# Sparse graph-attention layer: adjacency loads behind the first gathers, projection in two parts, scale and shift beside single searches, another order for tile 0's sum and for the end

## The edit

The SP queue issues adjacency loads 4 and 5 only when step 0's edge gathers have landed. Six query pairs instead of four are projected before the loop, and the rest are spread otherwise. In a group's first step the attention projection of four tiles is cut in two on TensorE, with the next step's lists between the halves, and VectorE takes its statistics behind the step's softmax normalisation. In steps 11 and 13 (`apart`) GpSimd does the scale behind the softmax normalisation, which VectorE follows with a search, and the shift a step later. The second norm on ScalarE moves to the next step for every group. Tile 0's sum goes before step 16's own. In the last two steps the output matmuls of gap 2 go behind the transposes of the softmax terms, output tiles of group a move behind the loop, the feed-forward of b and c alternates chunk by chunk, and the last two tiles are finished one by one by VectorE (with only the power on GpSimd) and stored one by one. The flag is read without waiting for the stores.

```diff
@@ -812,7 +812,7 @@
...
             wait(pe, ctx_ready, q.b)
-            if q.b == SUM0 + 1:
+            if q.b == SUM0:
                 pe.wait_ge(ctx0_ready, 1)
...
@@ -857,7 +857,7 @@
...
             pe.wait_ge(weighting0, 3)
-            pe.wait_ge(ctx_ready, SUM0 + 1)
+            pe.wait_ge(ctx_ready, SUM0)
             for k in range(KC):
...
@@ -904,6 +904,7 @@
...
             act.wait_ge(psum0, 2 * PIECES0 + 2)
+            act.wait_ge(main["attn_ps"], TILE0.group)
             for k in range(KC):
...
@@ -989,16 +990,19 @@
...
-        def post_pe_attn(pe, q, n, ctx_sem, ctx_value):
-            pe.wait_ge(ctx_sem, ctx_value)
-            pe.wait_ge(q["x_biased"], n + 1)
-            wait(pe, q["ff"], n * FC)
-            for j in range(q["g"]):
+        def post_pe_attn(pe, q, n, ctx_sem, ctx_value, js=None):
+            js = range(q["g"]) if js is None else js
+            if js[0] == 0:
+                pe.wait_ge(ctx_sem, ctx_value)
+                pe.wait_ge(q["x_biased"], n + 1)
+                wait(pe, q["ff"], n * FC)
+            for j in js:
                 to = tile_out(q, q["bank"], j)
...
                 last = add_residual(to, q["xT"], j)
-            last.then_inc(q["attn_ps"], 1)
+            if js[-1] == q["g"] - 1:
+                last.then_inc(q["attn_ps"], 1)
...
@@ -1019,17 +1023,18 @@
...
-        def post_pe_out(pe, q, n, js):
+        def post_pe_out(pe, q, n, js, each=False):
...
                     wait(pe, q["norm2"], n)
-                to = tile_out(q, q["bank"] + 2, j)
+                to = ps[:, q["bank"] + 2 + j, 0:D] if each else tile_out(q, q["bank"] + 2, j)
                 for f in range(FC):
...
                 last = add_residual(to, q["h1b"], j)
-                if j == q["g"] - 1:
+                if each or j == q["g"] - 1:
                     last.then_inc(q["out_ps"], 1)
...
@@ -1089,6 +1094,27 @@
...
+        def last_dve(dve, q, j):
+            y, o, moments, r = ps[:, q["bank"] + 2 + j, 0:D], q["out"][:, j, :], q["mv"][1][:, j, :], q["rstd"][1][:, j:j + 1]
+            dve.wait_ge(q["out_ps"], j + 1)
+            nc.vector.bn_stats(q["stats"][1][:, j, :], y).then_inc(q["link2"], 1)
+            dve.wait_ge(q["link2"], j + 1)
+            nc.vector.bn_aggr(moments, q["stats"][1][:, j, :]).then_inc(q["mv2"], 1)
+            dve.wait_ge(q["mv2"], j + 1)
+            nc.vector.tensor_scalar(r, moments[:, 1:2], EPS, None, ALU.add).then_inc(q["plink2"], 1)
+            dve.wait_ge(q["rstd2"], j + 1)
+            nc.vector.tensor_scalar(o, y, moments[:, 0:1], r, ALU.subtract, ALU.mult).then_inc(q["norm2"], 1)
+            dve.wait_ge(q["norm2"], j + 1)
+            nc.vector.tensor_tensor(o, o, rows["g2"][:], ALU.mult).then_inc(q["mul2"], 1)
+            dve.wait_ge(q["mul2"], j + 1)
+            nc.vector.tensor_tensor(o, o, rows["be2"][:], ALU.add).then_inc(q["final"], 1)
+        def last_pool(pool, q, j):
+            r = q["rstd"][1][:, j:j + 1]
+            pool.wait_ge(q["plink2"], j + 1)
+            nc.gpsimd.tensor_tensor(r, r, neg_half[:, 0:1], ALU.pow).then_inc(q["rstd2"], 1)
...
@@ -1248,10 +1274,10 @@
...
             eng.wait_ge(flag_ready, 1)
-            eng.wait_ge(main["stored"], GROUPS * 16)
-            eng.wait_ge(JOBS[GROUPS]["stored"], 16)
             raised = eng.value_load(flag[0:1, 0:1], min_val=0, max_val=1)
             with eng.If(raised > 0):
+                eng.wait_ge(main["stored"], GROUPS * 16)
+                eng.wait_ge(JOBS[GROUPS]["stored"], 2 * 16)
                 path(eng)
...
@@ -1266,16 +1292,23 @@
...
+        def finished(q):
+            return step_of_job(q)[0] - 1
+        def apart(q):
+            return step_of_job(q)[1] == 1 and finished(q) >= 0 and q.b + 2 < NB and STEPS[q.b + 2].T == 1
...
-        Q_BEFORE = 4
+        Q_BEFORE = 6
...
             if i == 0:
-                return ((4, 5), (), (6, 7), (8, 9), (10,), ())[gap]
-            return ((11,), (), (12, 13), (14,), (15,), ())[gap] if i == 1 else ()
+                return ((6,), (), (7, 8), (9, 10), (11,), ())[gap]
+            return ((12,), (), (13,), (14,), (15,), ())[gap] if i == 1 else ()
...
@@ -1290,7 +1323,7 @@
...
             if count == 3:
-                return {(2, 2): (0, 1), (2, 3): (2,), (2, 4): (3,)}.get((place, gap), ())
+                return {(2, 4): (0,)}.get((place, gap), ())
             return {(2, 3): (0,), (3, 2): (1,), (3, 3): (2,)}.get((place, gap), ())
...
@@ -1327,6 +1360,8 @@
...
+            sp.wait_ge(got_edges[STEPS[0].par], 2 * STEPS[0].U * 16)
             load_adj(sp, 4)
...
@@ -1349,14 +1384,21 @@
...
                     post_load(sp, JOBS[GROUPS], 0, JOBS[GROUPS]["t"])
-                if place == 1 and n >= 1:
+                if i >= 1 and apart(STEPS[i - 1]):
+                    m = finished(STEPS[i - 1])
+                    post_store(sp, JOBS[m], m, JOBS[m]["t"])
+                if place == 1 and n >= 1 and not apart(q):
                     post_store(sp, JOBS[n - 1], n - 1, JOBS[n - 1]["t"])
...
             post_store(sp, b, nb, b["t"])
-            post_store(sp, c, ne, c["t"])
+            for j in range(2):
+                sp.wait_ge(c["final"], j + 1)
+                sp.dma_start(out_rows[:, c["t"] + j, :], c["out"][:, j, :]).then_inc(c["stored"], 16)
             general(sp, general_sync)
+            sp.wait_ge(main["stored"], GROUPS * 16)
+            sp.wait_ge(c["stored"], 2 * 16)
...
@@ -1419,17 +1461,24 @@
...
+                if i >= 1 and apart(STEPS[i - 1]):
+                    pool.wait_ge(own_probs, i + 1)
+                    post_pool_final(pool, JOBS[finished(STEPS[i - 1])], finished(STEPS[i - 1]))
+                if apart(q):
+                    pool.wait_ge(own_probs, i + 1)
+                    pool.wait_ge(s_weights, 16 * WEIGHT_DMAS)
+                    post_pool_gain(pool, JOBS[n - 1], n - 1)
+                if soon:
+                    gather_edges(pool, soon)
                 for p in q_pairs(i, 2):
                     store_q(p)
-                if soon:
-                    gather_edges(pool, soon)
                 if 0 <= i - GATHER0 < PIECES0:
...
                         store_q(p)
-                if place == 1 and n >= 1:
-
+                if place == 1 and n >= 1 and not apart(q):
                     pool.wait_ge(edge_weighted, i + 1)
...
@@ -1446,9 +1495,8 @@
...
             post_pool_final(pool, b, nb)
-            post_pool_rstd(pool, c, ne, 1)
-            post_pool_gain(pool, c, ne)
-            post_pool_final(pool, c, ne)
+            for j in range(2):
+                last_pool(pool, c, j)
             general(pool, general_pool)
...
@@ -1510,6 +1558,8 @@
...
                     distance_act(act, STEPS[i + 1])
+                if place == 1 and n >= 1:
+                    post_act_norm(act, JOBS[n - 1], n - 1, 1)
                 dense(1)
...
@@ -1523,33 +1573,30 @@
...
                 dense(3)
-                if i == NB - 1:
-                    post_act_norm(act, JOBS[GROUPS - 1], GROUPS - 1, 0)
+                if i == SUM0:
+                    ctx0_act(act)
                 ctx_act(act, q)
                 dense(4)
-                if i == SUM0:
-                    ctx0_act(act)
                 dense(5)
...
                     post_act_x(act, JOBS[q.group], q.group)
-                if place == 0 and n >= 1:
-                    post_act_norm(act, JOBS[n - 1], n - 1, 1)
             a, b, c = JOBS[GROUPS - 2], JOBS[GROUPS - 1], JOBS[GROUPS]
             na, nb, ne = GROUPS - 2, GROUPS - 1, 0
+            post_act_norm(act, b, nb, 0)
             post_act_h1(act, b, nb)
-            post_act_ff(act, b, nb, range(0, 2))
             post_act_norm(act, c, ne, 0)
-            post_act_ff(act, b, nb, range(2, FC))
             post_act_h1(act, c, ne)
-            post_act_h1_bias(act, b, nb)
-            post_act_ff(act, c, ne, range(0, 4))
-            post_act_norm(act, a, na, 1)
+            for f in range(FC):
+                post_act_ff(act, b, nb, (f,))
+                post_act_ff(act, c, ne, (f,))
+                if f == 3:
+                    post_act_norm(act, a, na, 1)
+                if f == 5:
+                    post_act_h1_bias(act, b, nb)
             post_act_h1_bias(act, c, ne)
-            post_act_ff(act, c, ne, range(4, FC))
             post_act_norm(act, b, nb, 1)
-            post_act_norm(act, c, ne, 1)
             general(act, general_act)
...
@@ -1598,9 +1645,11 @@
...
             starts_pe(pe, TILE0)
-            for i in range(1, Q_BEFORE):
+            for i in range(1, 4):
                 project_q(i)
             lists_pe(pe, TILE0)
+            for i in range(4, Q_BEFORE):
+                project_q(i)
             starts_pe(pe, b1_)
...
@@ -1626,41 +1675,48 @@
...
                 if place == 0 and n >= 0:
-                    post_pe_attn(pe, now, n, ctx_ready, job_ctx_ready(n))
-                dense(1)
+                    post_pe_attn(pe, now, n, ctx_ready, job_ctx_ready(n), (0, 1))
```

(31 more changed lines are left out.)

## The computation

```python
mask = adj.astype(jnp.float32) + jnp.eye(n, dtype=jnp.float32)
q = (h @ Wq.T + bq).reshape(n, N_HEADS, D_K)
k = (h @ Wk.T + bk).reshape(n, N_HEADS, D_K)
v = (h @ Wv.T + bv).reshape(n, N_HEADS, D_K)
scores = jnp.einsum('nhd,mhd->hnm', q, k) / jnp.sqrt(jnp.float32(D_K))
scores = jnp.where(mask[None, :, :] == 0, jnp.float32(-1000000000.0), scores)
attn = jax.nn.softmax(scores, axis=-1)
ctx = jnp.einsum('hnm,mhd->nhd', attn, v).reshape(n, D_MODEL)
attn_out = ctx @ Wo.T + bo
h1 = _layer_norm(h + attn_out, ln1_g, ln1_b)
ff = jax.nn.relu(h1 @ W1.T + b1) @ W2.T + b2
h2 = _layer_norm(h1 + ff, ln2_g, ln2_b)
```

## Baseline

| | |
|---|---|
| time, median of 3 (lowest, highest) | 646.56 us (646.11, 647.59) |
| profiled execution: its own time, its span | 645.0 us, 643.2 us |
| PE busy | 525.8 us (82%) |
| DVE busy | 480.3 us (75%) |
| ACT busy | 169.9 us (26%) |
| POOL busy | 242.8 us (38%) |
| DMA | 141.08 MB, mean 219 GB/s |

### Its profile

The page is one execution under the profiler, slowest core; times in us unless marked ns, Lnnn a source line. Parts: engine busy times, 40 slices in busy tenths (PEclk is TensorE's granted clock), DMA queues, the critical chain, the costliest instruction groups (busy, mean ns, idle before and its releaser), DMA issues.

```text
span 643.2 us, 7652 instructions
## 1 busy us (share of the span) xinstructions
PE 525.8 (82%) x2434; PEld 414.5 (64%) x2434; DVE 480.3 (75%) x1210; ACT 169.9 (26%) x357; POOL 242.8 (38%) x370
## 2 busy tenths in 40 slices
PE   4999868966799889799989985897688949799790
PEld 3888657855468558757856862685347847478680
DVE  0788968986898989999999878968989791642000
ACT  1111301221323341252242334214211123222510
POOL 5010233552333355456534332432544351322222
PEclk9999877997799989899989988979857968799897
DMA  8999695995986879787796644165275423110010
GB/s 305 416 425 390 218 371 171 363 385 224 322 310 238 312 264 352 255 304 278 255 353 221 246 139 179 32 218 204 88 270 209 143 73 91 49 34 0 2 49 19
DMA packets 39211, 141.08 MB, mean 219 GB/s; under 512 B 4856, under 2 KB 15352, under 8 KB 35072
## 3 DMA queue, kind: packets, MB, share of 16 engines
q1 hardware_dynamic: 24320, 95.16, 39.9%
q0 software_dynamic: 13328, 43.55, 19.8%
q10 hardware_dynamic: 1520, 1.85, 0.8%
HBM read 123.74 MB, written 16.80 MB: 219 GB/s over the span
## 4 chain that ended last, share of the span: by engine, by line
DVE 45%; PE 35%; issue 9%; ACT 4%; DMA 4%; POOL 3%; SPq 0%; POOLq 0%; DVEq 0%; ACTq 0%
DVE found L493 14%; PE ps L1018 8%; PE ps L1569 6%; PE ps L1030 6%; PE ps L999 5%; PE ps L989 3%; DVE stats L1084 3%; DMA work<-q_table,row_of 2%; DVE slots L683 2%; DVE slots L670 2%; DVE slots L692 2%; PE ps L823 2%; ACT early L1074 1%; PE ps L865 1%; DMA xT_all<-in_xT 1%
## 5 line engine op out<-in xcount | busy, mean ns | idle before, releaser
L1018 PE MATMUL ps<-xT_all,w 128*128 128x512 f32 (+1 forms) x288 | 133.2, 610 | 12.3 <-ACT xT_all L1064 9.9
L493 DVE FIND_INDEX8 found<-ones,adj_buf 128x8 uint32<-128x4105 int32 (+5 forms) x40 | 138.7, 3467 | 0.0
L1030 PE MATMUL ps<-w,xT_all 128*128 128x256 f32 x512 | 122.9, 395 | 6.2 <-ACT xT_all L1064 3.2
L1030 PEld LDWEIGHTS ps<-w,xT_all 128*128 128x128 f32 x512 | 98.9, 198 | 21.6 <-ACT xT_all L1064 5.0
L1018 PEld LDWEIGHTS ps<-xT_all,w 128*128 128x128 f32 x288 | 57.6, 212 | 62.5 <-issue 46.1
L949 POOL DMA_INDIRECT slots<-kv_table,col_of x54 | 54.6, 1010 | 67.6 <-DVE col_of L567 56.0
L1084 DVE BATCH_NORM_STATS2 stats<-ps 128x6 f32<-128x256 f32 x64 | 22.9, 419 | 61.1 <-PE ps L989 61.1
L1064 ACT ACTIVATE xT_all<-ps,col_table 128x512 f32<-128x512 f32 (+1 forms) x72 | 45.5, 641 | 82.5 <-PE ps L1018 76.5
L1569 PE MATMUL ps<-early,xT_all 128*128 128x256 f32 x256 | 57.6, 387 | 9.3 <-DMA xT_all<-in_xT 9.3
L1569 PEld LDWEIGHTS ps<-early,xT_all 128*128 128x128 f32 x256 | 49.5, 194 | 16.2 <-issue 9.3
L823 PE MATMUL ps<-work,slots 128*128 128x128 f32 x160 | 33.8, 318 | 27.2 <-DVE slots L692 25.3
(11 more groups left out here) (165 smaller groups left out, 872.1 us busy)
## 6 DMA issues: line engine op xcount, KB each, us to landing
adj_buf<-in_adj SPq DMA_DIRECT2D x31, 2048.0 KB
xT_all<-in_xT SPq DMA_DIRECT2D x15, 512.0 KB, 21.8
kv_table<-slots POOLq DMA_DIRECT2D x7, 1024.0 KB, 12.1
slots<-kv_table SPq DMA_DIRECT2D x12, 512.0 KB
q_table<-slots POOLq DMA_DIRECT2D x16, 256.0 KB, 8.8
out_dram<-early SPq DMA_DIRECT2D x7, 512.0 KB
q_own<-q_table SPq DMA_DIRECT2D x12, 256.0 KB
slots<-in_adj SPq DMA_DIRECT2D x1, 2048.0 KB, 24.6
```

The lines of the kernel that those rows point to most:

```text
L493: last = nc.vector.max_index(dst, ones8[:], part)
L1018: last = nc.tensor.matmul(ps[:, q["bank"] + f % 2, 0:q["g"] * P], w1[:, k, f * P:(f + 1) * P], q["h1T"][:, k, :], start=(k == 0), stop=(k ...
L1030: nc.tensor.matmul(to, q["ffT"][:, f, j * P:(j + 1) * P], w2[:, f, :], start=(f == 0), stop=False)
```

## Expected

The prediction took VectorE to bound the loop and TensorE the kernel behind 560 us. Its terms, 4 + 10 + 7 + 8 + 5 + 6 = 40 us, about 33 kept, gave 613 us, range 603 to 626.

## On the chip

Run time went down by 5.6%.

The changed kernel takes 611.79 us (median of 4, 610.37 to 619.71), the kernel before 647.08 us (median of 4, 646.11 to 649.87). The ratio is 0.9441, with a 95% interval of 0.9399 to 0.9482: faster by about 35 us. The profiled execution took 610.37 us with a span of 608.2 us.

The account below looks back on a forecast made before the run.

Parts of the forecast that it names:

- Start: At the first gathers, VectorE idles 4.96 us beside two adjacency loads; holding the loads back was counted as 4 us.
- Tile 0's sum: Moved into TensorE's 7.10 us idle gap before the step's own sum, while VectorE idles 12.09 us: 7 us.
- Last step: VectorE's 6.91 us idle behind output matmuls and TensorE's small gaps go, TensorE's work stays: 5 us.
- End: From the last statistics on, a tile at a time on VectorE, flag's branch beside the last store: together 6 us.
- Scale and shift: In one-tile steps, four small VectorE operations of 2.33 and 2.24 us fall to about 0.2 under a search: 8 us.
- Projection: In six groups VectorE's wait for four tiles before statistics shrinks, lists after two tiles: 1.7 us each, 10 us.
- The 7 us withheld: Of 40 us about 33 kept, as gathers behind the scaling and a later ScalarE normalisation may give some back.

## Looking back

### Why the prediction was right in its total and wrong in its largest term

The kernel became 35 us faster, 647.1 to 611.8 us, chiefly because the end of the kernel, from step 17 on, lost waits on a serial path: 23.4 of the 35.0 us between the spans lie there. Three parts stand behind it, each undone alone: tile 0's sum ahead of the step's own is worth 7.3 us, the finish tile by tile with the flag read beside the last store 6.9 us, and the order of the last two steps and halves 4.2 us, this last within the noise of the times but plain in the trace. They come to 18.4 us. Where the other 5 us come from was not tried, but the parts do not simply add: step 17 took 31.6 us before, 28.9 with the sum alone put back, 17.7 with the order alone put back and 21.3 with the change.

The forecast was 613 us, made of 40 us of savings in six parts less 7 us for what might be given back. Its total came out right, and that was luck. Undone one at a time the six parts come to 19.5 us, some 20 less than forecast, and what filled the place had not been priced.

- **Start, 4 us forecast: 4.0 us measured.** Without the adjacency loads' wait for the first gathers the kernel took 616.2 us, 4.0 us more, with intervals that overlap, and VectorE waited 4.25 us for the gathers again.
- **Tile 0's sum, 7 us forecast: right.** Put back behind the step's own sum it cost 7.3 us (619.5 us), all in step 17, 28.9 against 21.3 us. The forecast took it for an idle gap filled; some 2.4 us of it are TensorE's clock, as half of the sum took 5.64 us in the old place and 3.29 in the new.
- **Last step, 5 us forecast: right in size, 4.2 us measured (614.5 us), not in its making.** It is made of 7.2 us won from step 18 on and 3.6 lost in step 17, where feed-forward relus on ScalarE now hold up an exponential for which VectorE waits 3.83 us. The forecast had not seen the second. It also took TensorE's work as fixed, and for the same 310 matmuls TensorE was busy 63.8 us with the old order and 59.9 with the new, at a granted clock of 0.95 and 1.00.
- **End, 6 us forecast: 6.9 us measured (617.7 us).** The mechanism was right, 3 us for the norm, scale and shift. The branch behind the store was put at 3 us with no row behind it. From the last store's issue to the end it is 8.7 us before and 4.3 after; 0.5 of that goes to the smaller store (landed in 1.7 us, the larger in 2.2), which leaves an estimate of some 3.8 us for the branch.
- **Scale and shift, 8 us forecast: too large, 5.4 us measured (617.4 us), 4.2 by the steps.** The step said that four small VectorE operations shrink from 2.2 to 0.2 us, and they did, 4.2 us in each of two steps. But behind the first of these steps TensorE was the later engine, and VectorE waited 4.21 us for it. I had counted time off VectorE as time off the kernel without asking where TensorE stood then. The Trainium skill (SBUF — State Buffer, Who interferes with whom) says that a VectorE instruction with two inputs in SBUF contends with a GpSimd instruction that reads SBUF, that a cast in its two-port mode contends with GpSimd too, and that the one issued second is blocked until the other has ended. The trace agrees: with scale and shift put back a cast of two columns took 2.33 us beside GpSimd's scale of 2.34 us, and 0.17 us without it.
- **Projection, 10 us forecast: wrong.** The step took the statistics' waits for four tiles, 16.6 us over six groups, for time on the path and counted 1.7 us of gain in each. The waits shrank (4.7 us are left), but others came in the same steps, for TensorE's lists, for its first matmul and for gathers. With the halves and the later statistics kept and only the lists put back behind the feed-forward chunks in a group's later steps the kernel took 600.0 us; with the whole part undone 602.0 us. The intervals of these two overlap, so no gain of the halves is shown.
- **What was missed: the part as made costs 8.3 us.** It put the lists ahead of the feed-forward chunks in every step, not only in those where the projection is cut. TensorE then waits for VectorE (4.63 us in step 7), the chunk's relu on ScalarE comes late, and the softmax exponential behind it in ScalarE's queue holds VectorE for 2.3 to 3.2 us in steps 3, 5, 7 and 9. Undoing that order alone saves 10.0 us. The forecast said that VectorE's idle time ends on TensorE or on a gather; in the kernel before it also ended on ScalarE, 2.57 us in step 11 and 2.74 in step 13, and the forecast had ScalarE only as a later normalisation.
- **The 7 us withheld: too little, and for the wrong causes.** The shortfall of the six parts was 20 us. I named gathers issued behind the scaling and a later normalisation on ScalarE. Gathers cost 1.00 and 1.55 us in steps 14 and 16, and with scale and shift put back the first was gone and the second 1.60 us, so the scaling explains 1 us at most. The normalisation stood in the same place in the kernel that took 600.0 us, where VectorE no longer waited for the exponential in steps 3, 5, 7 and 9.
- **An unpriced gain made up for a part of it.** Steps 0 and 1 together fell from 47.5 to 42.9 us. VectorE's waits of 2.08, 0.69 and 2.77 us in them, two of them for gathers, went down to 0.57 and 0.70 us. The change issues those gathers ahead of the query stores and projects two more query pairs before the loop. That they are the cause is read from the trace and was not tried, and it does not hold for all of it: in the kernel with scale and shift put back, which keeps this early work, VectorE waited 2.07 us in step 0 again. The adjacency wait is not the cause, as without it steps 0 and 1 stayed as short.

What stays open: the five parts that are worth something add up to 27.8 us when undone one at a time, less 8.3 us for the projection part, and so leave some 15 us of the 35 to the early query work and to parts that cover one another. How these share was not measured.

### What to carry to other kernels

Time taken off the busiest engine counts only as far as the next engine is ahead at that moment: look, in the step behind, at what that engine will wait for then. When work is reordered on one engine, check in the steps where no gain was meant which other queue carries that work's consumer ahead of something urgent; here the order of two groups of matmuls on TensorE reached VectorE through ScalarE's queue and cost 10 us. Work put into an idle gap of TensorE paid twice here, by the gap and by the clock that then stayed at full (28 matmuls in 3.29 us instead of 5.64). At the end of this kernel, where the engines work in turn, a flag's read and branch belonged beside the last store and not behind it.

### What the runs showed of the hardware

TensorE's clock fell behind an idle time that the change itself made. The windows of the kernel after around the lists of step 7 (length, busy time of PE, PEld, DVE, ACT and POOL, granted clock, DMA share, GB/s):

```profile
270.50:275.15 4.65, 0.03 (x1) 0.00 (x0) 4.55 (x10) 2.77 (x7) 3.74 (x4) 1.00 1.00 378
275.15:279.30 4.15, 4.15 (x10) 2.25 (x11) 2.00 (x11) 0.00 (x0) 2.41 (x3) 0.59 0.78 274
279.30:284.90 5.60, 5.60 (x19) 2.73 (x18) 4.59 (x5) 2.27 (x4) 3.85 (x5) 1.00 0.53 165
```

TensorE idled 4.63 us, and for the next 4.15 us the granted clock was 0.59, a mean of the two levels of 1.2 and 2.4 GHz, before it stood at full again. The four matmuls of the feed-forward chunk took 3.56 us there and 1.95 us in the kernel before. So of the 2.95 us that VectorE waited, some 1.6 us are an estimate of the clock's part, and the rest is the order's.

The same happened in step 17 of the kernel after. TensorE was busy 0.61 of the 4.12 us up to 529.12 us, and then ran at half clock, while ScalarE and VectorE waited for its feed-forward chunk:

```profile
529.12:535.00 5.88, 5.88 (x12) 3.30 (x13) 2.90 (x8) 0.69 (x1) 3.25 (x4) 0.50 0.45 134
```

With the old order of the last two steps the clock stayed at 1.00 through the whole step, and the same 58 matmuls took 14.31 us instead of 17.29.

The searches in VectorE took no longer beside GpSimd, 3.36 us beside its scale or shift and 3.36 us without either. The Trainium skill (SBUF — State Buffer, Who interferes with whom) has it that a VectorE instruction with at most one input in SBUF, outside the two-port modes, does not contend with GpSimd, and the trace agrees.
